# Routing of an expert mixture in groups of four tiles between the products of the shared expert

**Trace summary.** The page is one execution under the profiler, slowest core; times in us unless marked ns, Lnnn a source line. Parts: engine busy times, 40 slices in busy tenths (PEclk is TensorE's granted clock), DMA queues, the critical chain, the costliest instruction groups (busy, mean ns, idle before and its releaser), DMA issues. The chain is left out here.

```text
span 2917.2 us, 69083 instructions
## 1 busy us (share of the span) xinstructions
PE 2553.8 (88%) x24287; PEld 1964.5 (67%) x24301; DVE 1767.3 (61%) x4144; ACT 1308.0 (45%) x3086; POOL 1479.7 (51%) x1701
## 2 busy tenths in 40 slices
PE   5875999999999999997785697859999999997996
PEld 2434878787878787785564455647888888885664
DVE  5654757575757576774565682346666665653663
ACT  3542646464646464653441223325444445442431
POOL 5774757475757475764661125456554445322320
PEclk9997999999999999998995699979999999999996
DMA  4331111111111111110002407553333334210000
GB/s 146 121 126 51 46 35 45 28 45 36 45 28 44 33 45 31 41 33 10 24 4 88 122 0 256 181 167 109 93 84 81 71 85 97 64 41 14 4 4 30
DMA packets 219788, 189.90 MB, mean 65 GB/s; under 512 B 86433, under 2 KB 206899, under 8 KB 219491
## 3 DMA queue, kind: packets, MB, share of 16 engines
q1 hardware_dynamic: 203378, 150.88, 17.4%
q0 software_dynamic: 10624, 30.99, 4.4%
q10 hardware_dynamic: 5488, 3.94, 0.5%
HBM read 151.42 MB, written 34.31 MB: 64 GB/s over the span
## 5 line engine op out<-in xcount | busy, mean ns | idle before, releaser
L840 POOL TENSOR_TENSOR rk<-ss,neg_half 128x32 f32<-128x32 f32 x64 | 347.5, 5430 | 212.1 <-DVE ss L746 212.1
L940 ACT ACTIVATE score<-score,ntop 128x289 f32<-128x289 f32 x256 | 135.4, 530 | 257.7 <-DVE ntop L757 254.9
L1024 PE MATMUL banks<-x_hi,wk_hi 128*128 128x256 f32 x1024 | 219.2, 297 | 32.0 <-DVE kT L740 31.2
L1544 PE MATMUL banks<-rowsT,qk 128*128 128x257 f32 x1024 | 243.1, 380 | 0.9 <-ACT qk L1471 0.9
L1024 PE MATMUL banks<-x_hi,wk_lo 128*128 128x256 f32 x1024 | 211.1, 289 | 0.0
L1024 PE MATMUL banks<-x_lo,wk_hi 128*128 128x256 f32 x1024 | 210.3, 288 | 0.0
L740 DVE COPY kT<-banks 128x512 f32<-128x512 f32 x256 | 176.0, 688 | 52.5 <-PE banks L1024 50.3
L1544 PEld LDWEIGHTS banks<-rowsT,qk 128*128 128x128 f32 x1024 | 189.2, 190 | 27.4 <-ACT qk L1471 1.2
L918 ACT ACTIVATE ksq<-kT 128x512 f32<-128x512 f32 x256 | 161.2, 630 | 85.1 <-DVE kT L740 83.1
L1024 PEld LDWEIGHTS banks<-x_hi,wk_hi 128*128 128x128 f32 x1024 | 163.5, 196 | 35.5 <-DVE kT L740 25.8
L754 DVE CUSTOM_DVE_ANT_0 score<-banks,rkb 128x289 f32<-128x289 f32 x256 | 108.7, 457 | 120.4 <-PE banks L1075 73.6
(11 more groups left out here) (364 smaller groups left out, 6799.0 us busy)
## 6 DMA issues: line engine op xcount, KB each, us to landing
rowsT<-in_ctxT SPq DMA_DIRECT2D x64, 257.0 KB, 2.8
raw<-in_ctx SPq DMA_DIRECT2D x64, 256.0 KB, 2.7
wgu<-in_expert_gu SPq DMA_DIRECT2D x64, 256.0 KB, 3.3
rows<-in_ctx SPq DMA_DIRECT2D x64, 256.0 KB, 3.1
scratch_qT<-qT SPq DMA_DIRECT2D x16, 512.0 KB, 2.6
scratch_kT<-kT SPq DMA_DIRECT2D x16, 512.0 KB, 3.2
q<-scratch_qT SPq DMA_DIRECT2D x64, 128.0 KB
kT<-scratch_kT SPq DMA_DIRECT2D x64, 128.0 KB
```

The lines of the kernel that those rows point to most:

```text
L840: nc.gpsimd.tensor_tensor(m.rk[:], m.ss[:], kit.neg_half[:, 0:KF * H], ALU.pow).then_inc(s.rk, 1)
L940: nc.scalar.activation(m.score[:, c, :], m.score[:, c, :], ACT.Exp, bias=m.ntop[:, c:c + 1], accum_out=m.mass[:, c:c + 1]).then_inc(s.p, 1)
L1024: mm = nc.tensor.matmul(key_bank[i % 2][:, a * ROWS:(a + 1) * ROWS], w[:, f, pr * P:(pr + 1) * P], x[:, k, f, :], start=(at == 0), stop=(a ...
L1544: mm = nc.tensor.matmul(score[h][:, c - h * HALF, 0:CTX], m.qk[:, f, j, c * BT:(c + 1) * BT, :].rearrange("p h q -> p (h q)"), m.rowsT[:, ...
```

**Timings so far.**

- time, median of 3 runs: 2918.77 us (2916.77 to 2929.06)
- the profiled execution's own time: 2919.06 us
- its span: 2917.2 us
- busy over the whole span: PE, DVE, ACT, POOL: 88%, 61%, 45%, 51%
- first instruction of the routing tiles (first row tile on DVE): 1560.11 us
- first round of `MAX8` on `keyT`; first product of the shared expert: 1652.33 us; 1652.64 us
- last product of the shared expert ends; transpose of the lists starts: about 1751.6 us
- first DVE instruction of `experts`: 1753.90 us

**Reference program.**

```python
gu = x @ shared_gate_up_w                                   # x: layernorm of the residual
shared = _silu(gu[:, :Is]) * gu[:, Is:] @ shared_down_w     # Is = 512
shared = shared * jax.nn.sigmoid(x @ shared_gate_w)
probs = jax.nn.softmax(x @ gate_w, axis=-1)                 # E = 64
w, idx = jax.lax.top_k(probs, 8)
w = w / jnp.sum(w, axis=-1, keepdims=True)
e_flat = idx.reshape(-1)
onehot = jax.nn.one_hot(e_flat, E, dtype=jnp.int32)
pos = jnp.take_along_axis(jnp.cumsum(onehot, axis=0) - 1, e_flat[:, None], axis=1)[:, 0]
slot = jnp.minimum(pos, 128)
buf = jnp.zeros((E, 129, H), x.dtype).at[e_flat, slot].set(x[tok])
gu_e = jnp.einsum('ech,ehf->ecf', buf, expert_gate_up_w)
out_e = jnp.einsum('eci,eih->ech', _silu(gu_e[..., :I]) * gu_e[..., I:], expert_down_w)
...                                                         # gathered again, weighted, added to shared
```

**Change tried.**

`route` is rewritten without loops. Tiles are taken in groups of four: one copy of the logits, one comparison, one keep and one place operation per group, with `chosen`, `before` and `ones` in bf16; the places of a group are one chain of matmuls over 256 columns that reads the marks of all earlier tiles. The row transposes go two tiles to a bank, straight into one tensor for all tiles, without POOL's copy. PE's program sets the products of the shared expert (`inner`) between the transposes, logits and places of the groups. The weights are worked out once for all 16 tiles and stored with one transfer. The keys of tiles 0 to 7 lie on partitions 0 to 63, those of tiles 8 to 15 on partitions 64 to 127 with places counted from the end, so `keyT` is 128 partitions by 1024 columns; the two half lists are added through `ident` and its mirror image `anti`.

```diff
+        "anti": np.eye(P)[::-1], "first": np.broadcast_to(1.0 + CAP * np.arange(E_), (P, E_)),
...
+    GN, GT_, ROUNDS = NT // 4, 4, CAP // 8
+    HALF = GN // 2
+    SN, RT = IS // P, 8
+    RING = {use: i for i, use in enumerate(
+        [("rows", 0, 0), ("rows", 0, 1), ("rows", 1, 0), ("rows", 1, 1), ("rows", 2, 0), ("rows", 2, 1), ("keys", 0), ("rows", 3, 0), ("rows", 3, 1), ("keys", 1), ("keys", 2), ("keys", 3)])}
...
+            key=([P, HALF, GT_, E_], F32), far_key=([P, HALF, GT_, 2, E_], F32), keyT=([P, HALF * GT_ * P], F32), order=([P, CAP], F32), orderT=([CAP, P], F32), token=([CAP, E_], F32),
...
+                for n in range(NT):
+                    sp.wait_ge(s.xl, n + 1)
+                    sp.dma_start(d.routed_tiles[n][:, 0:D], m.rows[:, n % RT, :]).then_inc(stored[n % RT], 16)
+                    for e in range(n * (E_ // 2 // NT), (n + 1) * (E_ // 2 // NT)):
+                        early.load_one(sp, e, e, early.loaded)
+                sp.wait_ge(s.w, 1)
+                sp.dma_start(d.routed_tiles.rearrange("t p d -> p t d")[:, :, D:ROUTED], share).then_inc(s.weights_out, 16)
...
+                def group(g):
+                    return slice(GT_ * g, GT_ * g + GT_)
+                def rows(first, count):
+                    if first >= RT:
+                        dve.wait_ge(s.ring_ps, RING["rows", (first + count - RT) // GT_ - 1, 1] + 1)
+                    for n in range(first, first + count):
+                        if n >= RT:
+                            dve.wait_ge(stored[n % RT], 16 * (n // RT))
+                        norm.rows(m.rows[:, n % RT, :], n).then_inc(s.xl, 1)
+                def select(g):
+                    dve.wait_ge(s.lg_ps, g + 1)
+                    nc.vector.tensor_copy(m.logit[:, group(g), :], kit.psum(2)[:, 0:GT_ * (E_ + 1)].rearrange("p (t e) -> p t e", t=GT_)).then_inc(s.logit, 1)
+                    dve.wait_ge(s.logit, g + 1)
+                    for n in range(GT_ * g, GT_ * g + GT_):
+                        nc.vector.max(m.best[:, n, :], m.logit[:, n, 0:E_]).then_inc(s.best, 1)
+                    if g > 0:
+                        dve.wait_ge(s.chosen, g)
+                    for n in range(GT_ * g, GT_ * g + GT_):
+                        dve.wait_ge(s.best, n + 1)
+                        nc.vector.match_replace(m.rest[:, n % GT_, :], m.best[:, n, :], m.logit[:, n, 0:E_], -3.0e38).then_inc(s.rest, 1)
+                    dve.wait_ge(s.rest, GT_ * g + GT_)
+                    nc.vector.tensor_tensor(m.chosen[:, group(g), :], m.rest[:], m.logit[:, group(g), 0:E_], ALU.not_equal).then_inc(s.chosen, 1)
+                def put(g):
+                    ps = kit.psum(3)[:, 0:GT_ * E_].rearrange("p (t e) -> p t e", t=GT_)
+                    dve.wait_ge(s.place_ps, g + 1)
+                    if g == HALF:
+                        nc.vector.scalar_tensor_tensor(m.far[:], kit.psum(3)[:, GT_ * E_:(GT_ + 1) * E_], float(CAP - 1), wm.first[:], ALU.add, ALU.add).then_inc(s.far, 1)
+                    if g > 0:
+                        dve.wait_ge(s.key, g)
+                        dve.wait_ge(s.spot, GT_ * g)
+                    nc.vector.scalar_tensor_tensor(m.keep[:], ps, float(CAP), m.chosen[:, group(g), :], ALU.is_lt, ALU.mult).then_inc(s.keep, 1)
+                    if g < HALF:
+                        nc.vector.tensor_tensor(m.place[:], ps, wm.first[:].unsqueeze(1).to_broadcast([P, GT_, E_]), ALU.add).then_inc(s.placed, 1)
+                    else:
+                        dve.wait_ge(s.far, 1)
+                        nc.vector.tensor_tensor(m.place[:], m.far[:].unsqueeze(1).to_broadcast([P, GT_, E_]), ps, ALU.subtract).then_inc(s.placed, 1)
+                    dve.wait_ge(s.keep, g + 1)
+                    key = m.key[:, g] if g < HALF else m.far_key[:, g - HALF, :, 1, :]
+                    nc.vector.tensor_tensor(key, m.keep[:], wm.rank[:, group(g)].unsqueeze(2).to_broadcast([P, GT_, E_]), ALU.mult).then_inc(s.key, 1)
+                    dve.wait_ge(s.placed, g + 1)
+                    nc.vector.tensor_tensor(m.place[:], m.place[:], m.keep[:], ALU.mult).then_inc(s.place, 1)
+                    dve.wait_ge(s.place, g + 1)
+                    if g > 0:
+                        dve.wait_ge(s.address, g)
+                    for i in range(GT_):
+                        nc.vector.max(m.spot[:, i, :], m.place[:, i, :]).then_inc(s.spot, 1)
+                    dve.wait_ge(s.spot, GT_ * g + GT_)
+                    nc.vector.tensor_copy(kept.address[:, group(g), :], m.spot[:]).then_inc(s.address, 1)
+                def largest(r):
+                    if r == 0:
+                        dve.wait_ge(s.ring, len(RING))
+                    else:
+                        dve.wait_ge(s.struck, r)
+                    nc.vector.max(m.order[:, 8 * r:8 * r + 8], m.keyT[:]).then_inc(s.order, 1)
+                def strike(r):
+                    dve.wait_ge(s.order, r + 1)
+                    nc.vector.match_replace(m.keyT[:], m.order[:, 8 * r:8 * r + 8], m.keyT[:], 0.0).then_inc(s.struck, 1)
...
+                rows(0, 8)
+                nc.vector.tensor_copy(m.before[:], wm.before[:]).then_inc(s.c_set, 1)
+                select(0)
+                rows(8, 4)
+                select(1)
+                dve.wait_ge(s.c_set, 3)
+                put(0)
+                rows(12, 4)
+                select(2)
+                put(1)
+                select(3)
+                put(2)
+                put(3)
+                nc.vector.tensor_tensor(share, share, m.best[:, :, 0:1].to_broadcast([P, NT, E_]), ALU.subtract).then_inc(s.shift, 1)
+                largest(0)
+                strike(0)
+                dve.wait_ge(s.sgate_e, 1)
+                dve.wait_ge(s.e, 1)
+                nc.vector.tensor_tensor(share, share, m.chosen[:], ALU.mult).then_inc(s.weighed, 1)
+                dve.wait_ge(s.weighed, 1)
+                nc.vector.tensor_reduce(m.mass[:], share, AX.X, ALU.add).then_inc(s.mass, 1)
+                dve.wait_ge(s.mass, 1)
+                nc.vector.reciprocal(m.mass[:], m.mass[:]).then_inc(s.rmass, 1)
+                largest(1)
+                strike(1)
+                dve.wait_ge(s.rmass, 1)
+                nc.vector.tensor_tensor(share, share, m.mass[:].unsqueeze(2).to_broadcast([P, NT, E_]), ALU.mult).then_inc(s.w, 1)
+                largest(2)
+                dve.wait_ge(s.sgate, 1)
+                r = 2
+                for g, after in ((0, 5), (1, ROUNDS - 11)):
+                    for i in range(GT_):
+                        add(GT_ * g + i)
+                        if i % 2 == 0:
+                            strike(r)
+                            r += 1
+                        else:
+                            largest(r)
+                    for _ in range(after):
+                        strike(r)
+                        r += 1
+                        if r < ROUNDS:
+                            largest(r)
+                nc.vector.tensor_copy(m.orderT[:], kit.psum(2)[:, 0:P]).then_inc(s.orderT, 1)
+                add(8)
+                add(9)
+                dve.wait_ge(s.list_ps, 1)
+                nc.vector.tensor_scalar(m.token[:], kit.psum(3)[:, 0:E_], -1.0, float(B * S), ALU.mult, ALU.add).then_inc(s.tok1, 1)
+                for n in range(10, NT):
+                    add(n)
...
+                def keys_T(g):
+                    use, part = RING["keys", g], slice(DH * (g // HALF), DH * (g // HALF) + E_)
+                    act.wait_ge(s.ring_ps, use + 1)
+                    nc.scalar.copy(m.keyT[part, (g % HALF) * GS:(g % HALF + 1) * GS], kit.psum(use % 2)[part, :]).then_inc(s.ring, 1)
...
+                def places(g):
+                    if g == 0:
+                        pe.wait_ge(s.c_set, 3)
+                    pe.wait_ge(s.chosen, g + 1)
+                    if g > 0:
+                        pe.wait_ge(s.placed, g)
+                        pe.wait_ge(s.keep, g)
+                    if g == HALF:
+                        for j in range(GT_ * HALF):
+                            nc.tensor.matmul(kit.psum(3)[:, GT_ * E_:(GT_ + 1) * E_], m.ones[:], m.chosen[:, j, :], start=(j == 0), stop=(j == GT_ * HALF - 1))
+                    own = m.chosen[:, GT_ * g:GT_ * g + GT_, :]
+                    mm = nc.tensor.matmul(kit.psum(3)[:, 0:GT_ * E_], m.before[:], own.rearrange("p t e -> p (t e)"), start=True, stop=False)
+                    for j in range(GT_ * g):
+                        nc.tensor.matmul(kit.psum(3)[:, 0:GT_ * E_].rearrange("p (t e) -> p t e", t=GT_), m.ones[:], m.chosen[:, j, :].unsqueeze(1).to_broadcast([P, GT_, E_]),
+                                         start=False, stop=False)
+                    for by in range(1, GT_):
+                        mm = nc.tensor.matmul(kit.psum(3)[:, by * E_:GT_ * E_], m.ones[:], own[:, 0:GT_ - by, :].rearrange("p t e -> p (t e)"), start=False, stop=(by == GT_ - 1))
+                    mm.then_inc(s.place_ps, 1)
...
```

(281 more changed lines are left out.)

22 lines of the change are left out of this document (6 added, 16 removed).

**Effect.** Faster: a run takes 3.0% less time than it did.

The kernel after takes 2830.88 us (median of 4 runs, 2828.45 to 2836.67), the kernel before 2919.15 us (2916.77 to 2929.06): a ratio of 0.9699, 95% interval 0.9673 to 0.9725. That is 88.3 us less, 1.1 us under the low end of the forecast range.

The account below looks back on a forecast made before the run. PE was taken to bound the stage: products about 90 us plus routing about 25 us make 115, plus 5 and 5 us make 125 in place of 192, about 67 us saved, so 2852 us, range 2832 to 2880.

Parts of the forecast that it names:

- the old routing was bound by no engine but by tile-by-tile waits: Routing, 93 us: PE busy 49.0 us at clock 0.50, DVE 52.9 us, waiting tile by tile, 22.5 us at the keep.
- products set between would fill the gaps: In the stage, routing work and shared expert products run side by side, 125 us in place of 192.
- PE would set the end: In the changed stage, PE's work of about 115 us sets the end.
- DVE, with half the columns in the rounds, would not set the end: In the stage, list rounds halve to about 36 us and DVE's work, together about 85 us, stays under PE's.
- 85 was put: DVE's work in the stage: rounds about 36 us, routing operations about 35 us, adds and weights some 13 us.
- the sum: Stage length: PE's 115 us plus 5 us and 5 us makes 125 us in place of 192, about 67 us saved.
- 10 us for the start and gaps: Added to PE's work: 5 us for first rows, transposes and logits, 5 us for lower clock or waiting for marks.
- 90 was put: PE's shared expert products stay: 58.5 + 32.6 us, about 90 us, a few less at full clock.
- 25 was put: PE's routing share: 49.0 us at half clock becomes about 25 us at full clock, place chains left in it unchanged.
- 192 was put: Length of the old stage: 93 us of routing and the 99 us behind it.
- The way to the slower side: DVE's chain leaves PE gaps, clock stays 0.50, products cost 170 us: stage some 220 us, 2946 us in all; slower 0.02.
- the expert weights fit: Expert weight loads, DMA share 0.51 over 93 us, fit into the stage's 125 us.

**Why the prediction was right in direction and missed in size.**

The measured gain is 88.3 us of 2919.15 us (ratio 0.9699, interval 0.9673 to 0.9725); the prediction had 67 us and 2852 us, with a range down to 2832 us, and the time is 2830.88 us. In the traces the stage went from 198.9 to 114.9 us. The variants split these 84.0 us:

| stage length by the trace, us | products between the routing groups | routing first, products behind |
|---|---|---|
| half lists on 128 partitions | 114.9 (the kernel after) | 127.5 |
| whole lists on 64 partitions | 141.7 | 151.5 |
| the kernel before | | 198.9 |
| before, rounds over half the columns | | 197.0 |

The main cause is the rewritten routing, which takes four tiles per operation. Alone, with whole lists and with the products behind it, two groups ahead of their outputs, it took the stage from 198.9 to 151.5 us, 47.4 of the 84.0 us. Within that, the routing itself fell from 92.5 to 34.7 us from first row to first product. The stretch behind it gave 11 us back (101.3 to 112.5 us), as DVE's list rounds set its end. Half lists (the keys of each half of the tokens on 64 partitions of their own) then bring 24.0 us (151.5 to 127.5), and setting products between the groups 12.6 us (127.5 to 114.9); in the other order of the two steps, products between bring 9.8 us and half lists 26.8. How the 57.8 us of the routing divide over the grouping and what comes along with it (bf16 marks, row transposes two to a bank without POOL's copy, weights worked out once and behind the first product) is not shown: of these, only the marks were put back singly, in the kernel after, where that cost 12.8 us.

Point by point:

- That the old routing was bound by no engine but by tile-by-tile waits was right: PE was busy for 49.0 of 93 us at a clock of 0.50, DVE for 52.9. The prediction drew from it that products set between would fill the gaps. That is the smaller part. The grouped chain is short by itself, with four rounds of hand-overs in place of sixteen: with nothing set between, the keep operation, which marks the tokens that still fit into an expert's list, waited 0.4 us for the places in place of 22.5, and DVE was busy for 23.4 us in place of 52.9. Not all of that work is gone: 15.7 us of the 52.9 were the weights of the tiles, which now take 5.1 us behind the first product. Another part is a cost per instruction: a 128x64 operation took 0.225 us, the 128x256 one that replaces four of them 0.42 us. The Trainium skill, VectorE: DVE Perf Modes, section on the TRN2 errata, gives an f32 addition of two tensors as (N + 151) cycles at 0.96 GHz, measured there at 512 and 2048 elements. By it an estimate for the two is 0.224 and 0.424 us, and the trace agrees.
- That PE would set the end was right. With the place chains in f32 PE was busy for 12.8 us more in the stage, and the stage grew by 12.8 us.
- That DVE, with half the columns in the rounds, would not set the end was right: it is busy for 77.1 us, where 85 was put, and waits 14.6 us for PE at the adds of the outputs to the residual. It hung on the half lists: with whole lists the stage is 26.8 us longer, and PE waits for DVE at the adds (13.5 us) and at the lists (9.1 us). In the old order the same halving of the rounds' width was worth 1.9 us, as PE and its wait of 8.1 us for POOL came last there.
- The step that failed is the sum, "about 115 us" of PE and 10 us for the start and gaps, 125 us in place of 192. From the stage's first DVE operation to that of the next stage it was 110.3 in place of 194.3 us. PE's 115 us measured 104.3: the products took 57.9 + 28.3 = 86.2 us where 90 was put, and 104.3 - 86.2 = 18.1 us is left for routing where 25 was put. The 25 corrected the old 49.0 us for the clock alone and left the place chains as they were. These became cheaper. Before, and then after, by line:

```profile
L2554 PE MATMUL banks<-count,ones 128*128 128x64 f32 x32 | 10.2, 421 | 0.0
L2553 PE MATMUL banks<-chosen,before 128*128 128x64 f32 x32 | 10.1, 421 | 1.2 <-DVE chosen L2409 1.2
...
L2622 PE MATMUL banks<-chosen,ones 128*128 128x256 bf16 x24 | 3.1, 272 | 0.0
L2625 PE MATMUL banks<-chosen,ones 128*128 128x192 bf16 (+2 forms) x12 | 1.3, 219 | 0.0
L2620 PE MATMUL banks<-chosen,before 128*128 128x256 bf16 x4 | 1.1, 273 | 0.0
L2618 PE MATMUL banks<-chosen,ones 128*128 128x64 bf16 x8 | 0.4, 193 | 0.0
```

They take 5.9 us in bf16 for 20.3 us in f32 at half clock, where the clock alone would leave 10.2; that is 4 of the 7 us, the largest miss of the sum. The other 3 us are overlap of the records and not less work: line by line the stage's matmuls add up to 110.9 us, 6.6 us more than PE's busy time; those of the old routing added up to 55.4 us, 6.4 us more at half clock, which would be 3.2 us at full. The 10 us for start and gaps measured 6.0. These three terms are 14.7 us of the 17.0 by which the stage's gain exceeded the forecast 67 us; the other 2.3 us are the old stage's length, 194.3 us where 192 was put.

- The way to the slower side, products at a clock of 0.50, did not come about: the first 40 us had 0.86, all behind them 1.00. With routing first the routing part had 0.60 over 36 us, so the products between bring the clock up there. In the old tile-by-tile routing the clock was 0.50 throughout; behind a first wait of 7.1 us PE never waited more than 1.4 us at a time. The Trainium skill, TensorE: Matmul & The Clock Gate, section on HAM oscillation, tells of a kernel whose bursts of matmuls are shorter than the DMA waits between them and which starts each burst at the lower clock. The trace agrees in the level, 0.50; its waits are of another kind, as none of them is for a DMA.
- That the expert weights fit was right: the DMA share is 0.98 in the first 40 us (0.51 over 93 us before), 0.14 in the 58 us behind them and 0.00 from 1650 us on, so they land ahead of `experts` (1662.35 us).

The measured 88.3 us exceed the stage's 84.0 us by 4.3 us. The traces show 7.6 us less ahead of the stage and 0.6 us more behind it; as that first part varied by 10 us over seven executions whatever the kernel, no cause for it is claimed.

**What to carry to other kernels.**

Where a chain of small operations hands over between engines tile by tile, count its rounds before its work: routing rewritten for four tiles per operation went from 92.5 to 34.7 us before any product was set between. Then price each part in the order it will stand in: half-width list rounds were worth 1.9 us in the old order, where PE came last anyway, and 26.8 us in the new one, where PE asks for the lists ahead of the third group's outputs. A busy time at half clock is not a work estimate for the new form; re-price each of its chains by its own operations and types.

**What the hardware showed that was not expected.**

- Width over partitions is free for the list operations: `MAX8` over 64x2048 took 2284 ns and over 128x1024 1221 ns, and over 64x1024 1218 ns; `MATCH_REPLACE8` 2268, 1209 and 1200 ns.
- The row stores share a queue with the expert weights, as before, but now at a DMA share of 0.98 in place of 0.51, and DVE waited 4.4 us in all for them before it could write over the rows.
- A part of the program that is the same in all kernels ended between 1547.4 and 1557.6 us in seven profiled executions. In its last 30 us the granted clock was 0.73 in the trace of before (1525 to 1555 us) and 0.77 in that of after (1517.4 to 1547.4 us).
